# The 64-row tile of an expert's down projection: three-term fp32r over 512 columns, or plain fp32 as two column groups of 256

## The diff under test

The first two row tiles of the down projection stay as they are. The 64-row tile is computed from the unsplit `hid` and the unsplit `wraw` in plain fp32: for each f, columns 0 to 255 of the result go to partitions 0 to 63 and columns 256 to 511 to partitions 64 to 127 of the same bank, 8 matmuls of 256 columns in place of 12 of 512. The rows of that tile are gathered and scattered as half rows of 1 KB on 128 partitions, by a table of half row numbers. `hid` keeps all four chunks of two experts, `hparts` only 256 of the 320 rows. The buffer of the raw down weights is read by TensorE until the down projection ends, so the load that reuses it waits for that.

```diff
@@ -57,6 +57,8 @@
     RW = 4
     RS = 4
     wide_of = [min(P, CAP - r * P) for r in range(NR)]
+    HALF, LAST = E // 2, NR - 1
+    assert wide_of[LAST] == P // 2
     SCALE = float(D) ** -0.5
     FAR = float(1 << 20)
     TERMS = ((0, 0), (0, 1), (1, 0))
@@ -187,8 +192,8 @@
         xe = sb("xe", [P, 2, 2, KT, CAP], F32R)
         wsplit = sb("wsplit", [P, RS, 2, KT, FF], F32R)
         sg = sb("sg", [P, 2, CAP])
-        hid = sb("hid", [P, 2, CAP])
-        hparts = sb("hparts", [P, 2, KT, CAP], F32R)
+        hid = sb("hid", [P, 2, KT, CAP])
+        hparts = sb("hparts", [P, 2, KT, LAST * P], F32R)
 
 
         s_const, s_tab, s_bv, s_wr = sem("s_const"), sem("s_tab"), sem("s_bv"), sem("s_wr")
@@ -537,19 +542,28 @@
                 for r in range(NR):
                     wd = wide_of[r]
                     n = NR * x_ + r
-                    split_done(i)
+                    if r == 0:
+                        split_done(i)
                     if n >= 3:
                         w.wait_ge(s_y, n - 2)
                     elif n == 2:
                         w.wait_ge(s_att, 2 * NQ)
                     else:
                         w.wait_ge(s_vadd, TPQ * NQ)
-                    for j in range(3 * KT):
-                        f, (a, b) = j // 3, TERMS[j % 3]
-                        w.wait_ge(s_hhi, x_ * KT + f + 1)
-                        w.wait_ge(s_hlo, x_ * KT + f + 1)
-                        m = e.matmul(ybank[n % 3][0:wd, :], hparts[:, a, f, r * P:r * P + wd],
-                                     wsplit[:, i % RS, b, f, :], start=j == 0, stop=j == 3 * KT - 1)
+                    if r == LAST:
+                        for f in range(KT):
+                            for h in range(2):
+                                m = e.matmul(ybank[n % 3][h * wd:(h + 1) * wd, 0:HALF],
+                                             hid[:, x_ % 2, f, r * P:r * P + wd],
+                                             wraw[:, i % RW, f, h * HALF:(h + 1) * HALF],
+                                             start=f == 0, stop=f == KT - 1, skip_group_check=True)
+                    else:
+                        for j in range(3 * KT):
+                            f, (a, b) = j // 3, TERMS[j % 3]
+                            w.wait_ge(s_hhi, x_ * KT + f + 1)
+                            w.wait_ge(s_hlo, x_ * KT + f + 1)
+                            m = e.matmul(ybank[n % 3][:, :], hparts[:, a, f, r * P:(r + 1) * P],
+                                         wsplit[:, i % RS, b, f, :], start=j == 0, stop=j == 3 * KT - 1)
                     m.then_inc(s_down, 1)
 
             turn_weights(0)
@@ -742,7 +756,7 @@
                 e.activation(sg[:, n % 2], p_score[:, n % 2, 0:CAP], ACT.Silu).then_inc(s_silu, 1)
                 w.wait_ge(s_hid, n + 1)
                 w.wait_ge(s_down, NR * x_)
-                e.activation(hparts[:, 0, f, :], hid[:, n % 2], ACT.Copy).then_inc(s_hhi, 1)
+                e.activation(hparts[:, 0, f, :], hid[:, x_ % 2, f, 0:LAST * P], ACT.Copy).then_inc(s_hhi, 1)
 
             weights_hi(0)
             for tt in range(TPQ):
@@ -987,10 +1001,10 @@
             def table_out():
                 w.wait_ge(s_tabturn, 1)
                 for r in range(NR):
-                    wd = wide_of[r]
-                    e.tensor_copy(token_of[0:wd, r, :], p_misc[0:wd, 2 * r * NX:(2 * r + 1) * NX])
-                    d = e.tensor_copy(gate_of[0:wd, r, :], p_misc[0:wd, (2 * r + 1) * NX:(2 * r + 2) * NX])
-                d.then_inc(s_token, 1)
+                    e.tensor_copy(token_of[:, r, :], p_misc[:, 2 * r * NX:(2 * r + 1) * NX])
+                    e.tensor_copy(gate_of[:, r, :], p_misc[:, (2 * r + 1) * NX:(2 * r + 2) * NX])
+                e.tensor_scalar(half_row_of[:], p_misc[:, 2 * LAST * NX:(2 * LAST + 1) * NX], 2.0, which_half[:, 0:1],
+                                ALU.mult, ALU.add).then_inc(s_token, 1)
 
             def attention_done():
                 w.wait_ge(s_score, NS * QH)
@@ -1029,23 +1043,23 @@
                 n = x_ * KT + f
                 w.wait_ge(s_silu, n + 1)
                 w.wait_ge(s_up, n + 1)
-                if n >= 2:
-                    w.wait_ge(s_hhi, n - 1)
-                e.tensor_tensor(hid[:, n % 2], sg[:, n % 2], p_turn[:, n % 2, 0:CAP], ALU.mult).then_inc(s_hid, 1)
+                w.wait_ge(s_down, NR * (x_ - 1))
+                e.tensor_tensor(hid[:, x_ % 2, f], sg[:, n % 2], p_turn[:, n % 2, 0:CAP],
+                                ALU.mult).then_inc(s_hid, 1)
                 w.wait_ge(s_hhi, n + 1)
-                e.tensor_tensor(hparts[:, 1, f, :], hid[:, n % 2], hparts[:, 0, f, :].bitcast(F32),
+                e.tensor_tensor(hparts[:, 1, f, :], hid[:, x_ % 2, f, 0:LAST * P], hparts[:, 0, f, :].bitcast(F32),
                                 ALU.subtract).then_inc(s_hlo, 1)
 
             ybank = [p_proj[:, 0, :], p_proj[:, 1, :], p_att[:]]
 
             def y_out(x_):
                 for r in range(NR):
-                    wd = wide_of[r]
                     n = NR * x_ + r
+                    part = slice(0, HALF if r == LAST else E)
                     w.wait_ge(s_down, n + 1)
                     w.wait_ge(s_yb[x_ % 2], 16 * NR * (x_ // 2 + 1))
-                    e.scalar_tensor_tensor(out=yb[0:wd, x_ % 2, r, :], in0=ybank[n % 3][0:wd, :],
-                                           scalar=gate_of[0:wd, r, x_:x_ + 1], in1=yb[0:wd, x_ % 2, r, :],
+                    e.scalar_tensor_tensor(out=yb[:, x_ % 2, r, part], in0=ybank[n % 3][:, part],
+                                           scalar=gate_of[:, r, x_:x_ + 1], in1=yb[:, x_ % 2, r, part],
                                            op0=ALU.mult, op1=ALU.add).then_inc(s_y, 1)
 
             w.wait_ge(s_const, N_CONST)
@@ -1266,12 +1283,15 @@
                 w.wait_ge(s_clear, 2)
                 if x_ >= 2:
                     w.wait_ge(s_ys[x_ % 2], 16 * NR * (x_ // 2))
-                for r in range(NR):
-                    wd = wide_of[r]
+                for r in range(LAST):
                     e.indirect_dma_start(
-                        out=yb[0:wd, x_ % 2, r, :], out_offset=None, in_=out_rows[:, :],
-                        in_offset=bass.IndirectOffsetOnAxis(ap=token_of[0:wd, r, x_:x_ + 1], axis=0),
+                        out=yb[:, x_ % 2, r, :], out_offset=None, in_=out_rows[:, :],
+                        in_offset=bass.IndirectOffsetOnAxis(ap=token_of[:, r, x_:x_ + 1], axis=0),
                         bounds_check=TOK - 1, oob_is_err=False).then_inc(s_yb[x_ % 2], 16)
+                e.indirect_dma_start(
+                    out=yb[:, x_ % 2, LAST, 0:HALF], out_offset=None, in_=out_half_rows[:, :],
+                    in_offset=bass.IndirectOffsetOnAxis(ap=half_row_of[:, x_:x_ + 1], axis=0),
+                    bounds_check=2 * TOK - 1, oob_is_err=False).then_inc(s_yb[x_ % 2], 16)
 
             def split_lo(i):
                 x_, which = divmod(i, 3)
@@ -1282,14 +1302,19 @@
                                 ALU.subtract).then_inc(s_eloP, 1)
 
             def scatter_y(x_):
-                for r in range(NR):
-                    wd = wide_of[r]
+                for r in range(LAST):
                     w.wait_ge(s_y, NR * x_ + r + 1)
                     e.indirect_dma_start(
                         out=out_rows[:, :],
-                        out_offset=bass.IndirectOffsetOnAxis(ap=token_of[0:wd, r, x_:x_ + 1], axis=0),
-                        in_=yb[0:wd, x_ % 2, r, :], in_offset=None, bounds_check=TOK - 1,
+                        out_offset=bass.IndirectOffsetOnAxis(ap=token_of[:, r, x_:x_ + 1], axis=0),
+                        in_=yb[:, x_ % 2, r, :], in_offset=None, bounds_check=TOK - 1,
                         oob_is_err=False).then_inc(s_ys[x_ % 2], 16)
+                w.wait_ge(s_y, NR * (x_ + 1))
+                e.indirect_dma_start(
+                    out=out_half_rows[:, :],
+                    out_offset=bass.IndirectOffsetOnAxis(ap=half_row_of[:, x_:x_ + 1], axis=0),
+                    in_=yb[:, x_ % 2, LAST, 0:HALF], in_offset=None, bounds_check=2 * TOK - 1,
+                    oob_is_err=False).then_inc(s_ys[x_ % 2], 16)
 
             newton_steps(0)
             for tt in range(TPQ):
@@ -1432,6 +1457,7 @@
                     w.wait_ge(s_ehi, i - RW + 1)
                     if kind == 2:
                         w.wait_ge(s_eloP, before + 1)
+                        w.wait_ge(s_down, NR * (before + 1))
                     else:
                         w.wait_ge(s_eloD, 2 * before + kind + 1)
                 src = (w_gate, w_up, w_down)[which]
```

More of the change, by code:

```diff
@@ L66, in build @@
     out_rows = out.rearrange("b s e -> (b s) e")
+    out_half_rows = out.rearrange("b s (h e) -> (b s h) e", h=2)
     xn_rows = nc.dram_tensor("xn_rows", [TOK, E], F32, kind="Internal").ap()
@@ L113, in build @@
         gate_of = sb("gate_of", [P, NR, NX])
+        half_row_of = sb("half_row_of", [P, NX], U32)
```

(18 more changed lines are left out.)

## The program it belongs to

```python
xt = x.reshape(T, H)
probs = jax.nn.softmax(xt @ w_router, axis=-1)
top1 = jnp.argmax(probs, axis=-1)
gate = jnp.take_along_axis(probs, top1[:, None], axis=1)[:, 0]
...
g = jnp.einsum('ech,ehf->ecf', buf, w_gate)
u = jnp.einsum('ech,ehf->ecf', buf, w_up)
y = jnp.einsum('ecf,efh->ech', jax.nn.silu(g) * u, w_down)
out_tok = y.reshape(E * C, H)[jnp.clip(slot, 0, E * C - 1)]
out_tok = jnp.where(accepted[:, None], out_tok * gate[:, None], 0.0)
```

## Baseline

| | before |
|---|---|
| median of 3 runs | 2386.78 us |
| the profiled execution's own time | 2387.74 us |
| its span | 2385.9 us |
| TensorE matmul busy | 2251.9 us (94%) |
| TensorE weight load busy | 1995.9 us (84%) |
| VectorE busy | 1714.2 us (72%) |
| ScalarE busy | 1498.3 us (63%) |
| GpSimd busy | 1440.9 us (60%) |
| granted TensorE clock, 2000 to 2100 us | 1.00 |
| TensorE busy, 2000 to 2100 us | 100.00 us |
| DMA share and rate, 2000 to 2100 us | 0.62, 200 GB/s |

### Profiler output for the unedited kernel

The page is one execution under the profiler, slowest core; times in us unless marked ns, Lnnn a source line. Parts: engine busy times, 40 slices in busy tenths (PEclk is TensorE's granted clock), DMA queues, the critical chain, the costliest instruction groups (busy, mean ns, idle before and its releaser), DMA issues.

```text
span 2385.9 us, 57873 instructions
## 1 busy us (share of the span) xinstructions
PE 2251.9 (94%) x21300; PEld 1995.9 (84%) x21300; DVE 1714.2 (72%) x4311; ACT 1498.3 (63%) x4302; POOL 1440.9 (60%) x1821
## 2 busy tenths in 40 slices
PE   5999999999999999999999999979999999999999
PEld 5888788888888888878888888858989898989897
DVE  4788788887888878888888888875555555555553
ACT  2777777777777777777777777764444444444443
POOL 5456655665565665665566566527766666666663
PEclk8999999999999999999999999989999999999999
DMA  6455655655565655565565566456656565656561
GB/s 163 114 129 123 179 125 131 162 146 124 151 162 120 150 155 127 122 181 127 131 167 146 118 160 155 111 156 209 228 188 210 183 216 184 214 180 212 181 216 57
DMA packets 349915, 376.46 MB, mean 158 GB/s; under 512 B 169663, under 2 KB 235327, under 8 KB 347585
## 3 DMA queue, kind: packets, MB, share of 16 engines
q1 hardware_dynamic: 327616, 322.52, 50.1%
q0 software_dynamic: 22016, 50.24, 6.3%
HBM read 196.50 MB, written 88.23 MB: 119 GB/s over the span
## 4 chain that ended last, share of the span: by engine, by line
PE 57%; DVE 21%; SPq 8%; issue 6%; DMA 4%; ACT 2%; POOL 1%; DVEq 0%; POOLq 0%; ACTq 0%
DVE prob L915 10%; PE p_score L529 9%; PE p_turn L529 9%; PE p_proj L293 8%; PE p_proj L551 8%; SPq L1356 7%; PE p_turn L382 5%; PE p_att L551 4%; PE p_proj L303 4%; PE p_att L403 3%; PE p_score L368 3%; DVE den L937 2%; PE p_misc L502 2%; DVE xn L813 2%; DMA q_land<-stage 2%
## 5 line engine op out<-in xcount | busy, mean ns | idle before, releaser
L915 DVE CUSTOM_DVE_ANT_0 prob<-p_score,mask 128x384 f32<-128x384 f32 x768 | 576.0, 828 | 139.6 <-PE p_score L368 136.9
L648 ACT ACTIVATE prob<-prob,neg_max 128x384 f32<-128x384 f32 (+1 forms) x1024 | 595.1, 582 | 16.6
L382 PE MATMUL p_turn<-ident,prob 128*128 128x128 f32 x2816 | 433.3, 278 | 12.0 <-ACT prob L648 7.5
L293 PE MATMUL p_proj<-xt,wt 128*128 128x256 f32 x3072 | 393.3, 282 | 9.7 <-DVE xt L833 7.6
L368 PE MATMUL p_score<-ks,qn 96*128 96x384 f32 (+1 forms) x1024 | 342.4, 391 | 63.3 <-DVE row_max L915 55.4
L293 PEld LDWEIGHTS p_proj<-xt,wt 128*128 128x128 f32 x3072 | 383.8, 191 | 17.1 <-issue 17.1
L382 PEld LDWEIGHTS p_turn<-ident,prob 128*128 128x128 f32 x2816 | 331.5, 142 | 44.4 <-ACT prob L648 9.7
L662 ACT ACTIVATE probT<-p_turn 128x512 f32<-128x512 f32 x448 | 261.9, 585 | 139.3 <-PE p_turn L382 139.0
L1185 POOL CAST stage<-stage 128x256 fp32r<-128x256 f32 x256 | 101.6, 397 | 340.2 <-ACT stage L617 339.6
L368 PEld LDWEIGHTS p_score<-ks,qn 96*128 96x128 f32 x1024 | 170.0, 192 | 126.0 <-DVE row_max L915 114.1
L1198 POOL CAST qn<-q_land 96x1024 fp32r<-96x1024 f32 x128 | 257.4, 2019 | 0.0
(11 more groups left out here) (135 smaller groups left out, 4081.4 us busy)
## 6 DMA issues: line engine op xcount, KB each, us to landing
q_land<-stage SPq DMA_DIRECT2D x512, 64.0 KB, 2.0
ks<-stage SPq DMA_DIRECT2D x512, 64.0 KB
wraw<-in_L_ffn_w_gate SPq DMA_DIRECT2D x32, 1024.0 KB, 5.6
wraw<-in_L_ffn_w_up SPq DMA_DIRECT2D x32, 1024.0 KB, 6.7
wraw<-in_L_ffn_w_down SPq DMA_DIRECT2D x32, 1024.0 KB, 5.2
res<-in_L_attn_x SPq DMA_DIRECT2D x64, 256.0 KB, 3.3
sum_rows<-res SPq DMA_DIRECT2D x64, 256.0 KB, 3.0
xn_rows<-xn SPq DMA_DIRECT2D x64, 256.0 KB, 3.0
```

The costliest lines, as they stand in the source:

```text
L293: m = e.matmul(p_proj[:, r, 0:QT], wt[:, which, a, k, f * P:(f + 1) * P], xt[:, b, k, :], start=i == 0, stop=i == 3 * KT - 1)
L382: m = e.transpose(p_turn[:, n % 2, g * P:(g + 1) * P], prob[:, (s * QH + g) % SR, jj * P:(jj + 1) * P], ident[:])
L648: a = e.activation(prob[:, slot, 0:wd], prob[:, slot, 0:wd], ACT.Exp, bias=neg_max[:, par, T, g:g + 1], scale=SCALE, accum_out=row_sum[:, ...
L915: e.tensor_tensor_reduce(prob[:, slot, 0:CH * wd].rearrange("p (t c) -> p c t", c=CH), p_score[:, g % 2, 0:CH * wd].rearrange("p (c t) -> ...
```

## Expected

The prediction took TensorE's own work to bound the experts, as long as its inputs come in time. It summed 2387 - 32 (shorter tile) + 96 (stalls) to about 2450 us and predicted 2448 us, range 2425 to 2480.

## Timing with the edit

Change in run time: +5.8%.

The kernel with the change takes 2521.82 us (median of 4 runs, 2520.26 to 2532.81) against 2386.39 us before (4 runs). The ratio is 1.0575, with a 95% interval of 1.0542 to 1.0607: slower by 135 us.

A forecast was written before the change was run, and what follows sets the result against it.

The forecast's parts named there:

- TensorE sets the pace of the experts at full clock: In the experts, TensorE is busy all the time at granted clock 1.00, so its work sets the pace if inputs come in time.
- The column groups run side by side, four sets in 1.7 to 2.1 us, and save 1.0 us an expert, 32 us in all: In the 64-row down tile, 2.92 us before, four sets of two 256-column groups take 1.7 to 2.1 us, saving 32 us.
- The gate load's split starts 5.7 us late, 2.5 us are slack, 3.2 us stall TensorE: ScalarE's split waits 5.7 us for the gate load; TensorE, needing `hid` for its third chunk, stalls 3.2 us.
- The stall costs its own length and nothing behind it: In each expert the sum counts only the 3.2 us stall of TensorE, with no term for the clock behind it.
- The wait acts on 30 experts alike: The stall of 3.2 us happens for 30 experts, 96 us in all.
- The other two loads land before their splits: The two loads queued behind the gate load should still land before their splits.
- the slow side: Beyond 2480 us, if three loads issued together share bandwidth or 64-column groups don't run side by side.
- The strongest way to the other side: Gate weights land early enough for the slack, or other engines catch up; only the saving is left, 2355 us; faster 0.05.

## Looking back

### Why the prediction was right or wrong

The main cause of the measured outcome is one wait. The new down tile reads the raw down weights, so the next gate load, which reuses their buffer, is issued only when the down projection ends, just where ScalarE's split of those weights into high and low parts is due. With that wait alone added to the kernel before, the time rose from 2387.5 to 2541.3 us. With the change but without the wait (the tile reads the high part of the down weights, so that the raw buffer is free early, and leaves the low part out) it fell to 2363.0 us. The wait costs twice in each expert: TensorE stalls 2.85 us, and the granted clock falls behind the stall, which takes 1.84 us more; once, ahead of the second expert's down tile, it also holds up transfers that have nothing to do with it, for 15.2 us.

The forecast was 2448 us, in a range of 2425 to 2480; 2521.8 us were measured. The direction and the late load were right; the path behind the late load was told only as far as the stall, so that two terms were missing from the sum, and two others were off in size. An expert's cost is read below from the mean interval between the down tiles of one expert and the next.

- **TensorE sets the pace of the experts at full clock.** Right before the change (busy 640.00 of 640 us, granted clock 1.00). Wrong as an assumption for after it, see the clock below.
- **The column groups run side by side, four sets in 1.7 to 2.1 us, and save 1.0 us an expert, 32 us in all.** The four sets took 1.95 us, inside that, with the matmuls of the two groups starting some 6 ns apart and the next two 0.21 us later, so what the attention's 32-wide groups show holds for 64-wide ones. The saving was mis-sized: 0.64 us an expert (interval 23.78 to 23.14 us in the version without the wait). The tile itself is 0.97 us shorter (2.92 to 1.95), but TensorE's weight loads pause 0.35 us ahead of the tile and 0.38 us ahead of the chunk behind it, put down to issue, which the kernel before does not show there. The Trainium skill, "TensorEngine Tiling (Array Packing)", section "Key Properties", has it that changing the tiling mode drains TensorE; the two gaps stand just where the column groups begin and end, but no run here tests that cause.
- **The gate load's split starts 5.7 us late, 2.5 us are slack, 3.2 us stall TensorE.** Right, a little high: the load landed in 5.7 us at the median, the same as before, and the stall cost 2.85 us an expert (25.99 us an expert with matmuls nobody reads put into the stall, against 23.14 us without the wait); the trace has TensorE waiting 2.90 us a round.
- **The stall costs its own length and nothing behind it: this step failed.** The sum has only 3.2 us an expert for it, and so lets TensorE resume at the speed of before; the clock behind the stall was put at nothing without a reason. In the trace the granted clock is 0.51 for 3.3 us behind the idle stretch, and twelve matmuls take 3.54 us where they took 2.00; 28 of 29 rounds have such a slow chunk, of 2.40 to 3.57 us. With matmuls put into the idle stretch the clock stayed at 1.00 and the kernel took 2471.1 us in place of 2521.8. That is 1.84 us an expert, 55 us for 30 experts, the largest missing term.
- **The wait acts on 30 experts alike: this step missed what happens once.** The first held load stood ahead of the attention's last loads and stores in SyncE's order; these, the gathers and then TensorE (15.83 us idle) waited with it. With that load issued behind them, the interval from the first to the second expert's down tile fell from 45.46 to 30.28 us: 15.2 us.
- **The other two loads land before their splits.** Right: they landed 9.8 and 13.4 us after issue, and ScalarE never waited for them between 2000 and 2200 us. That three loads issued together would share the bandwidth and slow the first was named as the slow side; it didn't happen (5.7 us).

The account: +64 us by the forecast's own terms (96 - 32; its 2448 us is 3 us below what they give); the clock +55; the one long interval +15; the saving smaller, 30 x (1.0 - 0.64), +11; the stall smaller, 30 x (3.2 - 2.85), -10. Together +135 us, and 135.4 were measured. That they meet to the microsecond is partly luck: the terms come from single profiled executions, whose spans are 132.6 us apart, and the four runs with the change lie 13 us apart.

The strongest way to the other side, 2355 us with only the saving left, is what the version without the wait shows: 2363.0 us. It didn't come about because the slack was less than half of the 5.7 us.

### What to carry to other kernels

Before a change lets an engine read a buffer for longer, find the load that reuses it and the instruction that waits for that load; a load issued a whole round ahead can turn into one issued just when it is due. When a stall of TensorE is forecast, look what it does to the granted clock behind it, which here cost two thirds of the stall again, and look what else stands behind the held load in its queue's program order. A held load ahead of unrelated loads and stores holds them as well, here once.

### What the runs showed of the hardware

- Less than 3 us without a matmul were followed by the low clock: 2.67 us idle, then 0.51 for 3.3 us, and a slow chunk in 28 of 29 rounds. With only the wait added to the kernel before, 3.35 us idle were followed by a chunk at full speed (2.02 us) and 3.70 us by a slow one (2.35 us, and 3.18 us for the next); over 29 rounds 2.81 to 3.54 us idle stood ahead of the 15 fast chunks and 2.83 to 3.73 us ahead of the 14 slow ones. The length of the idle time alone did not tell whether the clock fell.
- Two plain fp32 column groups of 64 ran side by side: 8 matmuls of 256 columns in 1.95 us, 0.49 us a pair, the two of a pair starting some 6 ns apart, against 2.92 us for 12 fp32r matmuls of 512 columns.
- Three loads of 1 MB issued from one queue within 1.5 us landed in order, 5.7, 9.8 and 13.4 us after their issue, and the first one as fast as in the kernel before, where the next load went out 3.2 us behind it.
